# Ranking the edges chunk by chunk from joint four-bit histograms, with rows normalised two steps ahead and twelve blocks set aside

## The edit

Each pass no longer counts the whole array with one-hot rows. GpSimd makes two tables of 16 comparisons per edge (for the upper and the lower four bits of the digit), 13 TensorE matmuls multiply them into joint counts, and VectorE makes the bases from these. One-hot rows are made chunk by chunk; the running counts take 14 matmuls per chunk (7 of the chunk before, 7 of its own) where there were 7, and the second pass is 196 wide where it was 256. The start of a chunk is every 11/4 steps where it was 5/2, and the stores by GpSimd no longer wait for TensorE's steps. The second pass reads its payload back in two pieces. Rows are normalised two steps ahead, from step 7 on; ScalarE takes three of four tiles of the odd blocks during the passes. Layernorm batches are 8 blocks from block 32 on, and x is loaded 20 blocks deep where it was 14. There are twelve late blocks, spread over steps 10 to 87; they stay in SBUF, and w1 and w2 of four of them run between the first and the edge stage.

```diff
-    ND = 8
+    ND = 12
     NA = NB - ND
-    NX = 14
+    LATE_AT = tuple(10 + 7 * d for d in range(ND))
+    FILL = 4
+    XN = 4
+    NX = 20
     CH = 7
-    OH = 49
+    PIECES = ((0, 2), (2, 14))
+    HEX = 16
...
-            def __init__(self, n, onehots, bases, chunks, scatters, dram):
-                self.n, self.onehots, self.bases, self.chunks, self.scatters, self.dram = n, onehots, bases, chunks, scatters, dram
-            def made(self, k):
-                g = k - self.onehots
-                return range(OH * g, OH * (g + 1)) if 0 <= g < T // OH else range(0)
-            def chunk(self, k, lag=0):
-                for c in range(CHUNKS):
-                    if self.chunks + 5 * c // 2 + lag == k:
-                        return c
+            def __init__(self, n, first, joint, bases, dram, width):
+                self.n, self.joint, self.bases, self.dram, self.width = n, joint, bases, dram, width
+                self.starts = [first + 11 * c // 4 for c in range(CHUNKS)]
+            def picks_at(self, k):
+                for c, s in enumerate(self.starts):
+                    three = c + 1 == CHUNKS or self.starts[c + 1] - s == 3
+                    parts = ((), (0, 1, 2, 3), (4, 5, 6)) if three else ((0, 1, 2), (3, 4, 5, 6))
+                    if 0 <= k - s < len(parts) and parts[k - s]:
+                        return c, parts[k - s]
                 return None
+            def onehots_at(self, k):
+                if k == self.starts[0] - 1:
+                    return 0
+                return self.starts.index(k) + 1 if k in self.starts[:-1] else None
...
-            passes = (Pass(0, 0, 2, 4, 5, by_low), Pass(1, 49, 51, 53, 54, by_src))
+            passes = (Pass(0, 4, 2, 2, by_low, LOW), Pass(1, 47, 7, 8, by_src, HIGH))
             LN_OPS = 20
-            batches = [(0, 2), (2, 2)] + [(b, min(4, NB - b)) for b in range(4, NB, 4)]
+            LARGE = 32
+            batches = [(0, 2), (2, 2)] + [(b, 4) for b in range(4, LARGE, 4)] + [(b, min(8, NB - b)) for b in range(LARGE, NB, 8)]
...
+            def step_of(q):
+                return q - 1 if q < 9 else q - 2
...
+            def by_scalar(q):
+                k = step_of(q)
+                if k < 6:
+                    return TB
+                return 3 if q % 2 and any(ps.starts[0] - 1 <= k <= ps.starts[-1] + 2 for ps in passes) else TB // 2
...
-                def keep_pace(ps, t):
-                    half = 2 * ps.scatters + 5 * t // 6
-                    if half % 2 == 0:
-                        pool.wait_ge(xT_done, min(half // 2, NA))
-                    else:
-                        pool.wait_ge(b_done, min(half // 2 - 2, NA))
+                def compare(ps):
+                    n = ps.n
+                    pool.wait_ge(s_split, n + 1)
+                    if n:
+                        pool.wait_ge(s_hist, n)
+                    for table, digits, above in ((upto_high, digits_of(ps)[:, :], column[:, HEX:LOW + 1:HEX]),
+                                                 (upto_low, low_f[:, n, :], column[:, 1:HEX + 1])):
+                        nc.gpsimd.tensor_tensor(table[:, :].rearrange("p (t a) -> p t a", a=HEX),
+                                                above.unsqueeze(1).to_broadcast([P, T, HEX]),
+                                                digits.unsqueeze(2).to_broadcast([P, T, HEX]), ALU.subtract).then_inc(s_less, 1)
+                    for i, table in enumerate((upto_high, upto_low)):
+                        pool.wait_ge(s_less, 2 * n + i + 1)
+                        nc.gpsimd.tensor_scalar(table[:, :], table[:, :], 0.0, 1.0, ALU.max, ALU.min).then_inc(s_tab, 1)
                 def scatter(ps, c):
                     pool.wait_ge(s_rank, ps.n * CHUNKS + c + 1)
                     for j in range(CH):
                         t = c * CH + j
-                        keep_pace(ps, t)
...
+                compare(passes[0])
                 pool.wait_ge(s_edges, 16 * N_REST)
                 nc.gpsimd.tensor_copy(pay[:, :, 0:1], st_src[:, :].unsqueeze(2))
                 nc.gpsimd.tensor_copy(pay[:, :, 1:2].bitcast(i32), st_dst[:, :].unsqueeze(2))
                 nc.gpsimd.tensor_copy(pay[:, :, C_P:C_D], st3[:, :, :])
                 nc.gpsimd.tensor_copy(pay[:, :, C_D:C_RBF], st5[:, :, :])
                 nc.gpsimd.tensor_copy(pay[:, :, C_RBF:W], st32[:, :, :]).then_inc(s_pay, 1)
+                compare(passes[1])
                 pool.wait_ge(s_pay, 1)
                 for c in range(CHUNKS):
                     scatter(passes[0], c)
                 for s in s_scat:
                     pool.wait_ge(s, 16 * CHUNKS)
-                nc.gpsimd.dma_start(pay[:, :, :], by_low.rearrange("(p t) w -> p t w", t=T)).then_inc(s_back, 16)
-                pool.wait_ge(s_back, 16)
+                for i, (lo, hi) in enumerate(PIECES):
+                    rows = by_low[lo * CH * P:hi * CH * P, :].rearrange("(c p j) w -> p c j w", p=P, j=CH)
+                    nc.gpsimd.dma_start(pay[:, lo * CH:hi * CH, :].rearrange("p (c j) w -> p c j w", j=CH), rows).then_inc(s_back[i], 16)
+                for s in s_back:
...
+                def bases(ps):
                     n = ps.n
-                    d = digit_f[:, :].rearrange("p (c j) -> p c j", j=CH)
-                    nc.vector.tensor_tensor(equal[:, :, :, :], d.unsqueeze(3).to_broadcast([P, CHUNKS, CH, CH]),
-                                            d.unsqueeze(2).to_broadcast([P, CHUNKS, CH, CH]), ALU.is_equal).then_inc(s_digit, 1)
-                    dve.wait_ge(s_digit, 3 * n + 2)
+                    dve.wait_ge(s_hist, n + 1)
+                    dve.wait_ge(s_dve, 3)
+                    grid_step(nc.vector.tensor_tensor(joint[:, :, :], BANK_COUNT[:, 0:P].rearrange("p (j b) -> p j b", b=HEX),
+                                                      own_tile[:, :].unsqueeze(2).to_broadcast([P, P // HEX, HEX]), ALU.mult))
+                    grid_step(nc.vector.tensor_reduce(joint_sum[:, 1:HEX + 1], joint[:, :, :].rearrange("p j b -> p b j"), AX.X, ALU.add))
+                    grid_step(nc.vector.tensor_scalar(joint_rest[:, :], joint_sum[:, 0:HEX], -1.0, joint_sum[:, HEX:HEX + 1], ALU.mult, ALU.add))
+                    for i, part_ in enumerate((joint_sum[:, 0:HEX], joint_rest[:, :])):
+                        last = nc.vector.tensor_tensor(grid[:, n, i, :].rearrange("p (a b) -> p a b", b=HEX),
+                                                       part_.unsqueeze(1).to_broadcast([P, HEX, HEX]),
+                                                       own_row[:, 1 - i:1 - i + HEX].unsqueeze(2).to_broadcast([P, HEX, HEX]), ALU.mult)
+                    last.then_inc(s_base, 1)
...
+                def onehots(ps, c, between):
+                    g = ps.n * CHUNKS + c
+                    if g >= 3:
+                        dve.wait_ge(s_run, g - 1)
+                    for j in range(CH):
+                        last = nc.vector.tensor_scalar(onehot[:, g % 3, j, 0:ps.width], digits_h[:, 0:ps.width],
+                                                       digit_f[:, c * CH + j:c * CH + j + 1], None, ALU.is_equal)
+                        if j % 2:
                             between()
                     last.then_inc(s_oh, 1)
...
-                def counts(ps, g):
-                    pe.wait_ge(s_oh, ps.n * (T // OH) + g + 1)
-                    for t in ps.made(ps.onehots + g):
-                        last = nc.tensor.matmul(BANK_COUNT[:, 0:LOW], ident_h[:, :], onehot[:, t, :], start=t == 0, **start)
-                    if g == T // OH - 1:
-                        last.then_inc(s_count, 1)
-                def seeds(ps):
-                    pe.wait_ge(s_counts, ps.n + 1)
-                    nc.tensor.matmul(BANK_COUNT[:, 0:LOW], ones_h[:, :], counts_h[:, :], start=True, **start).then_inc(s_total, 1)
-                    nc.tensor.matmul(BANK_RUN[:, 0:LOW], before_h[:, :], counts_h[:, :], start=True, **start)
+                def joint_counts(ps):
+                    n = ps.n
+                    pe.wait_ge(s_tab, 2 * (n + 1))
+                    if n:
+                        pe.wait_ge(s_base, n)
+                    each = P // HEX
+                    for t in range(0, T, each):
+                        w = min(each, T - t) * HEX
+                        last = nc.tensor.matmul(BANK_COUNT[0:w, 0:w], upto_high[:, t * HEX:t * HEX + w], upto_low[:, t * HEX:t * HEX + w],
+                                                start=t == 0, **start)
+                    last.then_inc(s_hist, 1)
                 def running(ps, c):
-                    pe.wait_ge(s_pick, (ps.n * CHUNKS + c) * CH)
-                    for t in range((c - 1) * CH, c * CH):
-                        last = nc.tensor.matmul(BANK_RUN[:, 0:LOW], ident_h[:, :], onehot[:, t, :], start=False, **start)
+                    g = ps.n * CHUNKS + c
+                    pe.wait_ge(s_oh, g + 1)
+                    if g:
```

(148 more changed lines are left out.)

396 lines of the change are left out of this document (194 added, 202 removed).

## What the kernel has to compute

```python
h = jnp.maximum(_layernorm(x), 0.0)
xx = _resmlp(h, *mlp0)                      # every node
xs, xp, xd = (_resmlp(h, *mlp_m)[dst] for m in 1, 2, 3)   # per edge
s = xx + segment_sum(gs * xs, src)          # gs, gp, gd from edge attributes
p = segment_sum(gp * xp, src);  d = segment_sum(gd * xd, src)
y = s + (pa * pb).sum(-2) + (da * db).sum(-2)             # pa, pb = split(p @ w_pp), ...
out = x + _resmlp(y, *mlp4)
# _resmlp(x): h = x + silu(silu(x) @ w1 + b1) @ w2 + b2;  silu(h) @ wout
```

## Baseline

| what | value |
|---|---|
| median of the runs | 1190.8 us |
| the profiled execution: its own time / its span | 1191.83 us / 1190.0 us |
| TensorE matmul (PE) busy | 1110.6 us, 93% |
| VectorE (DVE) busy | 657.6 us, 55% |
| ScalarE (ACT) busy | 755.0 us, 63% |
| GpSimd (POOL) busy | 459.2 us, 39% |
| chain of waits that ended last | PE 86%, DVE 7%, DMA 2%, POOL 2% |
| first transposes of the edge stage start at | 390.32 us |

### Its profile

One profiled execution on the slowest core, in us unless ns is written; L12 is line 12 of the kernel. 1 busy time (PEld: TensorE's weight loads), 2 busy tenths in 40 slices (PEclk: granted clock), 3 DMA queues, 4 the chain that ended last, 5 costly groups with the idle time before them and its releaser, 6 DMA issues.

```text
span 1190.0 us, 23079 instructions
## 1 busy us (share of the span) xinstructions
PE 1110.6 (93%) x6787; PEld 753.0 (63%) x6787; DVE 657.6 (55%) x2466; ACT 755.0 (63%) x1417; POOL 459.2 (39%) x423
## 2 busy tenths in 40 slices
PE   1899999699994799999999999999889999999998
PEld 0567776477773466666666666667446666666665
DVE  9889894998894355565565565566312222222222
ACT  2388999299995455655555556555456666666654
POOL 3067764047776436555565565563400000000000
PEclk9899999899997899999999999999999999999999
DMA  7289788377875124334333333334338888888874
GB/s 219 68 265 328 258 256 290 124 232 249 251 248 176 37 53 64 74 60 70 56 50 53 58 49 56 58 45 84 55 125 258 249 265 256 259 257 264 257 248 150
DMA packets 163871, 192.57 MB, mean 162 GB/s; under 512 B 58082, under 2 KB 82570, under 8 KB 163519
## 3 DMA queue, kind: packets, MB, share of 16 engines
q1 hardware_dynamic: 125742, 146.40, 41.1%
q0 software_dynamic: 23920, 19.29, 10.3%
q10 hardware_dynamic: 14112, 25.70, 5.6%
HBM read 95.11 MB, written 96.20 MB: 161 GB/s over the span
## 4 chain that ended last, share of the span: by engine, by line
PE 86%; DVE 7%; DMA 2%; POOL 2%; issue 1%; SPq 1%; ACT 1%; POOLq 0%; ACTq 0%; DVEq 0%
PE bank L1003 7%; PE quad L991 7%; PE bank L1557 6%; PE quad L995 5%; PE bank L1567 5%; PE bank L818 5%; PE quad L802 5%; PE bank L1631 4%; PE quad L811 4%; PE bank L1599 4%; PE bank L1632 4%; DVE onehot L596 3%; PE quad L980 3%; PE quad L787 2%; PE bank L1670 2%; PE quad L1640 2%
## 5 line engine op out<-in xcount | busy, mean ns | idle before, releaser
L1213 POOL DMA_INDIRECT node_sums<-rowout,row_i x98 | 155.0, 1581 | 188.0 <-ACT rowout L1475 165.5
L920 DVE TENSOR_TENSOR rowout<-bank,xin 128x512 f32<-128x512 f32 x98 | 67.7, 691 | 252.4 <-PE bank L1003 252.4
L1003 PEld LDWEIGHTS bank<-wo_sb,s 128*128 128x128 f32 x784 | 102.8, 191 | 47.8 <-issue 47.8
L1246 DVE SCALAR_TENSOR_TENSOR h<-bank,b_sb,hT 128x512 f32<-128x512 f32 (+1 forms) x75 | 55.5, 740 | 138.9 <-PE bank L1567 138.9
L438 POOL DMA_INDIRECT edges_by_src<-pay,rank_i x98 | 97.7, 997 | 82.9 <-DVE rank_i L626 51.0
L438 POOL DMA_INDIRECT edges_by_low<-pay,rank_i x98 | 97.7, 997 | 70.9 <-DVE rank_i L626 38.3
L818 PEld LDWEIGHTS bank<-wo_sb,s 128*128 128x128 f32 x720 | 94.4, 191 | 43.7 <-issue 42.8
L491 DVE BATCH_NORM_STATS2 stat<-xin 128x6 f32<-128x128 f32 x392 | 105.2, 283 | 18.5 <-DMA xin<-in_x_dram 18.5
L716 ACT ACTIVATE xn<-xin,nbias,rnorm 128x128 f32<-128x128 f32 x210 | 100.6, 491 | 17.7 <-DVE nbias L542 17.7
L72 POOL DMA_INDIRECT yin<-node_h,er x98 | 94.8, 968 | 35.0 <-issue 29.6
L1003 PE MATMUL bank<-wo_sb,s 128*128 128x128 f32 x784 | 103.5, 275 | 0.9 <-DVE rowout L920 0.9
(11 more groups left out here) (206 smaller groups left out, 2349.4 us busy)
## 6 DMA issues: line engine op xcount, KB each, us to landing
xin<-in_x_dram SPq DMA_DIRECT2D x196, 256.0 KB, 3.7
node_h<-xn SPq DMA_DIRECT2D x98, 256.0 KB, 2.6
yin<-node_sums SPq DMA_DIRECT2D x98, 256.0 KB, 4.0
out_dram<-rowout ACTq DMA_DIRECT2D x98, 256.0 KB, 3.8
node_sums<-rowout SPq DMA_DIRECT2D x90, 256.0 KB
border_sums_by_tile<-border_sums SPq DMA_DIRECT2D x24, 256.0 KB, 2.0
pay<-edges_by_low POOLq DMA_DIRECT2D x1, 2058.0 KB, 11.6
node_sums<-zeros SPq DMA_DIRECT2D x8, 256.0 KB
```

The lines of the kernel that those rows point to most:

```text
L1003: last = nc.tensor.matmul(BANK_O[:, j * P:(j + 1) * P], s3[:, s, j * P:(j + 1) * P], wo_sb[:, m, :], start=True, stop=True)
L1213: nc.gpsimd.indirect_dma_start(out=ysum, out_offset=bass.IndirectOffsetOnAxis(ap=row_i[:, t % 2, j:j + 1], axis=0), in_=urow[:, t % 2, j, ...
```

## A guess before measuring

TensorE was taken to bound the kernel where its stretch is full. Gains of 13 (start), 8 (turn), 17 (end of stage) and 4 us (clock), 42 in all, less 3, gave 1190.8 - 39 = 1152 us, range 1136 to 1170.

## Measured

Slower: a run takes 1.2% more time than it did.

The kernel after takes 1204.5 us (median of 7 runs, 1203.8 to 1209.7), the kernel before 1190.7 us beside it. The ratio is 1.0124, with a 95% interval of 1.0107 to 1.0141: slower by 1.2%, where 1152 us had been forecast.

The account below looks back on a forecast made before the run.

Parts of the forecast that it names:

- less 3: Steps where VectorE, with one-hots and picks together, is slower than TensorE: 3 us taken off the 42 us gain.
- The start: First 60 us, TensorE idle 30.6: one-hots leave, only a chunk stands ahead of the first picks; 13 us back.
- The turn between the passes: 210 to 240 us, 10.6 us idle: second histogram made early, only the read back left; 8 us back.
- The end of the stage: 360 to 390 us, 19.2 us idle: last chunk starts at step 82 of 98, four late blocks fill the gap; 17 us.
- The clock: Counts and running counts: 196 running matmuls replace 196 counts, TensorE's work equal, fewer at the low clock; 4 us.
- The final stage keeps its work: Final stage: its work was claimed to stay the same, with no term in the sum.
- The other side: First stage: VectorE makes each of 98 steps 0.5 us longer, 49 us, about 1201 us; slower by over 0.2%: chance 0.04.

## Looking back

### Why the prediction was wrong

The forecast was 1152 us (1136 to 1170), from 42 us of idle or slow time of TensorE to be won, less 3. The kernel took 1204.5 us.

- **The main cause of the slowdown: GpSimd's table operations held VectorE up.** The forecast said that "the histogram comes from GpSimd's tables", and gave these operations no price on VectorE, as they ran on another engine. Between 14.9 and 61 us small operations of VectorE took 0.99 to 5.38 us beside them, which covers 30 us; their like take 0.15 to 0.43 us. With all tables made by VectorE the kernel took 1188.8 us, 15.7 less, no different from before (ratio 0.9994, 0.9982 to 1.0005). With GpSimd's operations then added again as idle work it took 1213.7 us. It is not the wait for their results, since in that kernel there was none. The Trainium skill, page "SBUF — State Buffer", section "Who interferes with whom", says that VectorE and GpSimd share one pair of ports under an exclusive lock, and that a VectorE instruction with two SBUF inputs contends with a GpSimd instruction that reads SBUF. The trace agrees: at 16.60 a `tensor_tensor` on 8 elements ended with GpSimd's operation, 2.79 us later. Two things go beyond that sentence. Beside GpSimd's `tensor_scalar` three `tensor_tensor` were let go 1.1 to 1.4 us before it ended (the one from 19.52 at 23.47, GpSimd's at 24.82). And the longest hold, 5.38 us, was of a `tensor_scalar`, which has one SBUF input; it lasted to the end of GpSimd's operation (30.29 beside 30.27). That the ports are the reason is the Trainium skill's account; the runs show that running side by side is enough.
- **How the hold became time.** VectorE's first ranks came late, so GpSimd's first store left at 74.8 us (56.4 with the tables on VectorE), the last of the pass at 207.9 us (190.9), and the second pass waits for the read back behind it. In the five kernels that were run with the second pass at the same step, 995 to 997 us pass from that store to the end. The forecast counted idle time of TensorE stretch by stretch and had no such chain in it.
- **The hold is not the whole miss.** It is 15.7 us of the 52.5 between 1152 and 1204.5. With it gone the kernel still only equals the kernel before, so the other 36.8 us are gains that were forecast and did not come. By the profile of the kernel with the tables on VectorE, the first 150 us idle 5.3 us more, where 13 were to be won; the turn 0.4 us less, for 8; TensorE is busy 3.3 us longer, for 4 less; and 240 to 330 us idles 3.0 us, where the kernel before idled none. Only the end of the stage came: 15.1 us, for 17.
- **The start, 13 us to be won.** In the first 150 us TensorE's idle time rose from 32.8 to 54.5 us. Of these 21.7 us the tables are 16.4: with them on VectorE it is 38.1, still 5.3 more than before. The forecast had priced full steps of VectorE at 3 us in all, but VectorE has one-hots, picks and the early statistics in the same steps: with ScalarE normalising one tile more of every second block in the first pass the kernel took 6.5 us less again, at 1182.3. And the premise held only in part: with the tables on VectorE, TensorE's third block starts at 29.8 us where it started at 36.2, but the counting that went away had also filled 15 us of TensorE's time, so its idle time in the first 60 us is 32.5 us beside 30.6.
- **The turn between the passes, 8 us to be won.** Nothing came: 10.8 us idle in 150 to 240 before, 10.4 after. The forecast left only the read back there; but the read back begins after the last store of the first pass, which leaves at 207.9 us and lands 4.9 us later, and VectorE, in the order of its program, stands still for it for 8.4 us. The stores of a pass take 126 us (98 of 0.99 us, with 0.30 us between), and the first one left only at 74.8. With the second pass four steps later (and the tables on VectorE) the kernel took 6.3 us less, but the idle time in 150 to 240 us fell only from 10.4 to 8.6.
- **The end of the stage, 17 us to be won.** Right in kind and nearly in size: 14.3 us less idle time in 330 to 420 us. The four late blocks fill the gap, which is 13.4 us long where it was 18.7 (386.4 to 399.75 and 371.6 to 390.3).
- **The clock, 4 us.** The wrong sign: TensorE's busy time rose by 4.2 us. The granted clock, a mean between its two levels of 1.2 and 2.4 GHz, was 0.84, 0.94 and 0.94 of full in the three stretches from 30 to 120 us, where TensorE idled more, and the kernel before had 0.89, 1.00 and 1.00; 130 of the 172 matmuls of w2 in the first stage took 618 ns on average, where all took 592. The clock did rise where the stage ends (1.00 for 0.74 in 360 to 390 us), but there the kernel before had little work to slow, 10.8 us. That the clock is all of the 4.2 us is not shown.
- **"The final stage keeps its work" was false,** and cost the sum nothing. From its first transposes to the end it takes 315.1 us where it took 311.7: four more late blocks have their wout there, about 0.9 us each, and the first stage has it no longer.
- **The other side.** The strongest way to a slower kernel was named as VectorE, with 1201 us, near the time that came. But it was priced as 0.5 us in each of 98 steps, by load alone. What came was a series of holds in the first 61 us; the load of the steps was the smaller part. That its number lay near the time was luck.

The measured loss is then, by the profiled runs: 21.7 us more idle time in the first 150 us, 14.3 less at the end of the stage, 1.3 more elsewhere, and 4.2 more busy time: 12.9 us, the difference of the spans (1202.9 - 1190.0).

### What to carry to other kernels

Work moved to GpSimd isn't free for VectorE: before moving it, ask whether both read SBUF at the same time, and price every VectorE operation that starts beside a GpSimd operation at what is left of that operation, above all in a stretch where VectorE is full and its small steps follow one another. Here each pass put 17.5 to 17.7 us on GpSimd for tables that VectorE makes in 4.6. The trace of the kernel before already had such a hold to price it by: beside GpSimd's 2.81 us copy of the payload at 23.28 us, two one-hots that take 0.46 us together elsewhere took 3.49. Follow also what the delayed engine feeds: a late first rank here moved 98 stores and all that waits for the last of them. And when work is taken away from the start of a kernel, look at which engine's idle time it had filled: TensorE's idle time didn't fall when its counting went.

### What the runs showed of the hardware

- A VectorE `tensor_scalar` on 8 elements took 5.38 us beside a GpSimd `tensor_scalar`; alone it takes 0.15.
- Beside a GpSimd `tensor_scalar` of 5.5 to 5.6 us, three VectorE `tensor_tensor` ended 1.1 to 1.4 us before it, and later ones that began before its end ran in 0.14 to 0.17 us; VectorE `tensor_scalar` operations ended within 0.03 us of it (24.85 beside 24.82, 30.29 beside 30.27).
- It goes both ways. Where VectorE made its tables while GpSimd made its idle ones, GpSimd's first table operation took 6.20 us instead of 3.62, and VectorE's second 5.18 instead of 1.78.
- GpSimd's `tensor_scalar` on 1568 bf16 values, with one input, took 5.5 us, more than its `tensor_tensor` from f32 to bf16 on as many, 3.0 to 3.6 us.
